# A graph-attention layer: both residuals ahead of a projection's low part, the pair's third projection one step later, the second statistics two steps earlier

## The chip, the core and the metric

The kernel runs on one core of one Trainium2 chip. Its time is the device time of one execution in microseconds; lower is better. TensorE does the matmuls and the transposes, VectorE, ScalarE and GpSimd the elementwise work, and SyncE issues every DMA.

## The reference

One layer of attention over a graph, for 8 batches of 1024 tokens, width 256, 8 heads of depth 32:

```python
q = (x @ Wq.T + bq); k = (x @ Wk.T + bk); v = (x @ Wv.T + bv)      # heads of depth 32
logits = einsum('bhqd,bhkd->bhqk', q, k) / sqrt(32)
logits = logits + log(clip(adj, 1e-8))[:, None, :, :]
attn = softmax(logits, axis=-1)
out = einsum('bhqk,bhkd->bhqd', attn, v)          # heads side by side again
out = out @ Wo.T + bo
return layer_norm(x + out, gamma, beta)           # over the 256 columns
```

## The kernel before

**Pairs and steps.** The 8192 rows of queries are worked on in 32 pairs of 128-row tiles, four pairs to a batch. A pair (its number is `g`, its place in the batch `i`) has 16 steps. Step `j` stands for one unit: one head for one of the two tiles, in the order of `ORDER`. For a unit, TensorE multiplies queries by keys into `score` (`scores`, L534), VectorE adds the logarithm of the adjacency and takes the row's extreme (`logits`, L833), ScalarE takes the exponential with the row's sum (`exponential`, L714). For 12 of the 16 units TensorE then transposes the 128x1024 tile in two halves, a and b, of four 128x128 blocks (`transposes`, L563), and ScalarE (L767), or VectorE for half a of steps 4, 5, 11 and 12 (L900), copies each half from PSUM to `probs_T`. The other four units, those of steps 0, 3, 6 and 9, are transposed in 32x32 blocks by VectorE (`turn`, L848), and 16 DMAs per pair (`regroup`, L331), which SyncE issues once the turn of step 9 is done, put the pieces in place. The turn of step 0 of the next pair waits until all 16 have landed, since it writes the buffer they read.

**Lookahead.** Each engine's program is one list in order of steps. Scores and logits run three units ahead of the step, exponentials two: at step 10 TensorE issues the scores of unit 13, VectorE the logits of 13, ScalarE the exponential of 12. `scores` needs the logits of two units before, because there are two score buffers.

**The previous pair and the next batch.** Into the same steps goes the end of the pair before: its values product (L592), its output projection at step 9 (`output_projection`, L611, four records to a tile), the residual sum on VectorE (`residual`, L872), the statistics (`statistics`, L877, and `mean_variance`, L882), and the layer norm on GpSimd. For the first seven batches, 28 pairs, so do the projections of the next batch, three to a pair at `PROJ_STEPS`. A pair at an even place of its batch projects outputs 0, 1 and 2 and one at an odd place 3, 4 and 5. Outputs 0 to 3 are channels of keys and queries: six matmuls of 512 columns (L473), then ScalarE writes the high part (`high_part`, L696), and VectorE the low part (`low_part`, L801), which needs the high part. Outputs 4 and 5 are values: twelve matmuls of 256 columns (L484), and one VectorE operation (`values_out`, L807). The third projection of a pair is output 2 (channels) or output 5 (values). The high part of output 2 goes to `proj_out0`, and waits until the stores of output 0 from that buffer have landed.

**The ring.** Transposed halves, output projections, projections and the broadcast inverses share three PSUM banks, `ring`, in one fixed order, `bank_uses`, which is also the order of TensorE's program. Before it writes a bank TensorE waits (`ring_free`) until the user three places earlier has been read out: an output projection by its residual, a projection by its low part or `values_out`, a half by its copy.

Of the kernel before, what the change touches and what calls it, by code (L numbers as in the profile page):

```python
# [29 lines left out]
QT = 2  # L30
# [30 lines left out]
NORM_STEPS = (0, 8)  # L61
OUT_STEPS = (9, 9)

PROJ_STEPS = (0, 6, 9)
OUTS_PAIR = len(PROJ_STEPS)
SPLIT_STEP = 12
assert OUTS_PAIR * PPB == OUTS * HALVES

RESID_STEPS = (9, 10)
STATS_STEPS = (10, 13)  # L70
VECTOR_TAKES_A = (4, 5, 11, 12)


def unit(j):

    return ORDER[j]
# [6 lines left out]
def turned(j):  # L83

    return unit(j)[0] in TURNED_HEADS
# [5 lines left out]
def bank_uses(g):  # L91
# [3 lines left out]
    for j in range(UNITS):  # L95
# [6 lines left out]
        if has_prev:  # L102
            order += [("out", t) for t in range(QT) if OUT_STEPS[t] == j]
        if j in PROJ_STEPS and projecting:
            order.append(("proj", PROJ_STEPS.index(j)))
        if has_cur and not turned(j):
# [4 lines left out]
def evacuator(item):  # L111

    return "vector" if item[0] == "a" and item[1] in VECTOR_TAKES_A else "scalar"
# [15 lines left out]
def bank_of(g, item):  # L129
    return PLACE[g, item] % RING  # L130


def graph_attention(nc, x, xT, adj, wqT, wkT, wvT, woT, bq, bk, bv, bo, gamma, beta, out):
# [10 lines left out]
    with ExitStack() as ctx:  # L144
# [114 lines left out]
        def straight_units(g, j):  # L259
            return (UNITS - TURNED_UNITS) * g + sum(not turned(x) for x in range(j + 1))  # L260
# [204 lines left out]
        def _(pe):  # L465
# [140 lines left out]
            def output_projection(g, t):  # L606
                if t == 0:

                    pe.wait_ge(attn_ready, QUADS * g + QUADS)
                for quad in range(QUADS):  # L610
                    mm = nc.tensor.matmul(ring[bank_of(g + 1, ("out", t))][:, 0:D], attn_T[quad][:, t * P:(t + 1) * P],  # L611
                                          wo[:, quad, :], start=(quad == 0), stop=(quad == QUADS - 1))
                mm.then_inc(out_proj_ready, 1)
# [4 lines left out]
            def attend(g, b, i, has_prev, has_cur, has_next, projecting):  # L618
                first = not has_prev
                for j in range(UNITS):  # L620
# [24 lines left out]
                    for t in range(QT):  # L645
                        if j == OUT_STEPS[t] and has_prev:
                            ring_free(g, ("out", t))
                            output_projection(g - 1, t)
                    if j in PROJ_STEPS and projecting:
                        n = PROJ_STEPS.index(j)  # L650
                        h, o = i // 2, OUTS_PAIR * (i % 2) + n
# [15 lines left out]
        def _(act):  # L667
# [56 lines left out]
            def copy_inverse(g, quad):  # L724
                act.wait_ge(inv_broadcast, QUADS * g + quad + 1)
                nc.scalar.copy(inv_bcast[quad][:], ring[bank_of(g + quad, ("inv", quad))][:, 0:PAIR]).then_inc(inv_copied, 1)

            def attend(g, b, i, has_prev, has_cur, has_next, projecting):
                for j in range(UNITS):
# [20 lines left out]
                    for half in range(2):  # L750
                        if half == 1 and j == INV_STEPS[1] and has_prev:
                            copy_inverse(g - 1, 1)
                        if half == 1 and j == INV_STEPS[0] and has_cur:
                            copy_inverse(g, 0)
                        if half == 1 and j in PROJ_STEPS and projecting:
                            n = PROJ_STEPS.index(j)
# [18 lines left out]
        def _(dve):  # L775
# [6 lines left out]
            def split_x(raw, b, h):  # L782
                n = HALVES * b + h
                dve.wait_ge(x_hi_ready, n + 1)
                hi, lo = (x_hi1, x_lo1) if raw is x_raw1 else (x_hi, x_lo)
                nc.vector.tensor_tensor(lo[:], raw[:], hi[:].bitcast(F32), ALU.subtract).then_inc(x_lo_ready, 1)  # L786
# [11 lines left out]
            def low_part(dst, hi, bank, n, o):  # L798

                dve.wait_ge(proj_hi_done, 4 * n + o + 1)  # L800
                nc.vector.scalar_tensor_tensor(dst, bank, (bk_col if o < 2 else bqs_col)[:, o % DC:o % DC + 1],  # L801
                                               hi.bitcast(F32), ALU.add, ALU.subtract).then_inc(proj_done, 1)
# [38 lines left out]
            def turn(g, j):  # L841

                head, t = unit(j)
                dve.wait_ge(probs_ready, UNITS * g + j + 1)
                if j == 0 and g > 0:

                    dve.wait_ge(regrouped, REGROUPS * g)
                nc.vector.transpose(turned_probs[:, :, TURNED_HEADS.index(head), :, t, :].rearrange("p g k r -> p k g r"),  # L848
                                    neg_logits[j % LSLOTS][:].rearrange("p (k g r) -> p k g r", k=KT, g=GROUPS)
                                    ).then_inc(turned_ready, 1)  # L850

            def inverse(g, quad):

                dve.wait_ge(probs_ready, UNITS * g + QUAD_LAST[quad] + 1)
                nc.vector.reciprocal(inv_sum[quad][:], row_sum[quad][g % 2][:]).then_inc(inv_ready, 1)  # L855

            def normalise(g, quad):

                dve.wait_ge(pv_done, QUADS * g + quad + 1)
                dve.wait_ge(inv_copied, QUADS * g + quad + 1)  # L860
                nc.vector.tensor_tensor(attn_T[quad][:], attn[:, 0:PAIR], inv_bcast[quad][:],  # L861
                                        ALU.mult).then_inc(attn_ready, 1)

            def residual(g, t, first):
                dve.wait_ge(out_proj_ready, QT * g + t + 1)
                if t == 0:

                    dve.wait_ge(x_bo_ready, g + 1)
                    if not first:

                        dve.wait_ge(normed_ready, g)
                nc.vector.tensor_tensor(resid[:, t, :], ring[bank_of(g + 1, ("out", t))][:, 0:D], x_bo[:, t, :],  # L872
                                        ALU.add).then_inc(resid_ready, 1)
# [10 lines left out]
            def attend(g, b, i, has_prev, has_cur, has_next, projecting):  # L884
                for j in range(UNITS):
                    if j in NORM_STEPS and has_prev:
                        normalise(g - 1, NORM_STEPS.index(j))
                    if has_cur:
                        head, t = unit(j)
                        for half in range(2):  # L890
                            use = ("ab"[half], j)
                            if j == 0 and not has_prev and half == 0:

                                dve.wait_ge(first_stored, 16 * 16)
                            if j in QUAD_FIRST and has_prev and half == 0:

                                dve.wait_ge(pv_done, QUADS * g + QUAD_FIRST.index(j) - 1)
                            if not turned(j) and evacuator(use) == "vector":
                                dve.wait_ge(half_b_ready if half else half_a_ready, straight_units(g, j))
                                nc.vector.tensor_copy(probs_T[head // QH][:, head % QH, half * HK:(half + 1) * HK, t * P:(t + 1) * P],  # L900
                                                      ring[bank_of(g, use)][:, :].rearrange("p (k q) -> p k q", k=HK)
                                                      ).then_inc(vector_evac, 1)
                        if turned(j):
                            turn(g, j)
                    if has_cur:
                        if j + AHEAD < UNITS:
                            logits(g, j + AHEAD)
                        elif has_next:
                            logits(g + 1, j + AHEAD - UNITS)
                    if j == SPLIT_STEP and projecting and i == 1:  # L910
                        split_x(x_raw, b + 1, 1)
                    if j == SPLIT_STEP and i == 3 and b + 2 < B:
                        split_x(x_raw, b + 2, 0)
                    if j in PROJ_STEPS and projecting:
                        n = PROJ_STEPS.index(j)
                        h, o = i // 2, OUTS_PAIR * (i % 2) + n
                        buf, bank = proj_out[o % 2], ring[bank_of(g, ("proj", n))][:, :]
                        if o < 4:
                            low_part(buf[:, 1, :], buf[:, 0, :], bank, HALVES * (b + 1) + h, o)
                        else:  # L920

                            dve.wait_ge(stored[o % 2], 16 * (STORES[-1] * (HALVES * b + h) + STORES[o // 2]))
                            values_out(buf[:, 0, :].bitcast(F32).rearrange("p (s q d) -> p s q d", s=2, q=QUADS),
                                       bank, OUTS * (HALVES * (b + 1) + h) + o + 1)
                    if j in QUAD_LAST and has_cur:
                        inverse(g, QUAD_LAST.index(j))
                    if j in RESID_STEPS and has_prev:
                        residual(g - 1, RESID_STEPS.index(j), g == 1)
                    if j in STATS_STEPS and has_prev:
                        statistics(g - 1, STATS_STEPS.index(j))  # L930
                    if j == STATS_STEPS[-1] + 1 and has_prev:
                        mean_variance(g - 1)

            over_pairs(attend)


# [91 lines left out]
```

## Time and profile before

| | us |
|---|---|
| median of 3 runs | 1253.48 (1245.76 to 1261.0) |
| the profiled execution | 1250.43 |
| its span, first to last instruction | 1248.6 |
| TensorE busy (matmul) | 1123.9, 90% |
| ScalarE busy | 1053.2, 84% |
| VectorE busy | 986.1, 79% |
| GpSimd busy | 431.4, 35% |

The span has 32 pairs of 33 to 40 us. No engine is busy all the time, and a TensorE that is shown busy need not be at its peak, so the shares alone don't tell what a step is worth; that is read from the waits of its stretch.

### The profile page before, as it was taken

The page shows a single profiled execution, that of the slowest core. Times are in us where ns is not written, and L with a number is a line of the kernel's source. Part 1 is how long each engine was busy: PE and PEld are TensorE (multiplying, and loading weights), DVE is VectorE, ACT ScalarE, POOL GpSimd, SP SyncE. Part 2 cuts the span into 40 slices and gives each one's busy share as a digit, 9 for nine tenths or more (in the row PEclk, how much of TensorE's full clock was granted, in tenths as well). Part 3 has the DMA queues.
Part 4 walks back from the last instruction along what each step waited for, and adds up shares of the span by engine and source line. Part 5 has one row for each costly group of instructions (what it writes and reads, how often), then busy time and mean ns, then how long its engine had stood idle before and what let it go on. Part 6 is the DMA issues. An engine that isn't in the chain of part 4 may idle for free.

```text
span 1248.6 us, 24996 instructions
## 1 busy us (share of the span) xinstructions
PE 1123.9 (90%) x9344; PEld 809.5 (65%) x9344; DVE 986.1 (79%) x1716; ACT 1053.2 (84%) x1876; POOL 431.4 (35%) x359
## 2 busy tenths in 40 slices
PE   5599998999989999999989999999999999989996
PEld 5366676666666666676766667666666666656664
DVE  4488887788888878788777888778788787878883
ACT  3498888888888988889888888888889898879994
POOL 2022234443134442234443233442234442144434
PEclk9699999999999999999999999999999999989999
DMA  9885788768886679956798667885778676855543
GB/s 333 306 245 161 239 245 252 219 180 251 262 276 201 195 244 274 266 181 200 247 248 277 193 200 244 251 270 161 235 241 269 209 203 211 254 177 139 141 111 93
DMA packets 157622, 277.95 MB, mean 223 GB/s; under 512 B 15680, under 2 KB 87872, under 8 KB 157504
## 3 DMA queue, kind: packets, MB, share of 16 engines
q1 hardware_dynamic: 157504, 276.36, 73.0%
q8 instruction: 76, 1.25, 0.4%
q14 instruction: 42, 0.34, 0.1%
HBM read 126.36 MB, written 82.84 MB: 168 GB/s over the span
## 4 chain that ended last, share of the span: by engine, by line
PE 35%; DVE 26%; ACT 17%; SPq 8%; DMA 7%; issue 6%; POOL 0%; DVEq 0%; POOLq 0%; ACTq 0%
DVE neg_logits L833 14%; PE attn L592 12%; PE ring L563 11%; ACT neg_logits L714 9%; SPq L331 7%; ACT probs_T L767 6%; PE score L534 5%; DMA probs_T<-turned_probs 5%; DVE turned_probs L848 5%; DVE probs_T L900 3%; PE ring L611 2%; ACT proj_out L696 2%; PE ring L473 1%; DVE proj_out L801 1%; DVE resid L872 1%
## 5 line engine op out<-in xcount | busy, mean ns | idle before, releaser
L833 DVE CUSTOM_DVE_ANT_0 neg_logits<-score,adj_log 128x1024 f32<-128x1024 f32 x512 | 617.1, 1211 | 114.9 <-PE score L534 114.9
L714 ACT ACTIVATE neg_logits<-neg_logits,neg_max 128x1024 f32<-128x1024 f32 x512 | 593.9, 1160 | 55.3 <-DVE neg_max L833 54.3
L563 PE MATMUL ring<-ident,neg_logits 128*128 128x128 f32 x3072 | 464.5, 282 | 62.0 <-DVE resid L872 33.4
L563 PEld LDWEIGHTS ring<-ident,neg_logits 128*128 128x128 f32 x3072 | 360.0, 143 | 213.0 <-issue 86.4
L767 ACT COPY probs_T<-ring 128x512 f32<-128x512 f32 x640 | 356.5, 588 | 84.0 <-PE ring L563 81.8
L534 PE MATMUL score<-k_stack,q_early 128*128 128x512 f32 x768 | 264.8, 433 | 38.4 <-DVE neg_max L833 20.6
L592 PE MATMUL attn<-probs_T,v_sb 128*32 128x256 f32 x4096 | 263.4, 387 | 0.3 <-ACT probs_T L767 0.3
L980 POOL COPY inv_wide<-inv_sum 128x256 f32<-128x256 f32 x64 | 25.5, 399 | 644.3 <-DVE inv_sum L855 644.3
L950 POOL TENSOR_SCALAR adj_log<-adj_log 128x1024 f32<-128x1024 f32 x64 | 177.5, 2775 | 103.6 <-DMA adj_log<-adj 103.6
L592 PEld LDWEIGHTS attn<-probs_T,v_sb 128*32 128x32 f32 x4096 | 114.6, 110 | 90.0 <-issue 36.1
L848 DVE STREAM_TRANSPOSE turned_probs<-neg_logits 128x1024 f32<-128x1024 f32 x128 | 158.7, 1240 | 17.2 <-DMA probs_T<-turned_probs 14.2
L534 PEld LDWEIGHTS score<-k_stack,q_early 128*128 128x128 f32 x768 | 122.5, 192 | 58.6 <-DVE neg_max L833 32.2
L900 DVE COPY probs_T<-ring 128x512 f32<-128x512 f32 x128 | 86.9, 679 | 47.7 <-PE ring L563 47.5
L714 ACT ACTIVATION_READ_ACCUMULATOR neg_logits<-neg_logits,neg_max 128x1 f32 x512 | 101.5, 198 | 0.0
L534 PE MATMUL score<-k_stack,q_late 128*128 128x512 f32 x256 | 94.8, 453 | 0.0
L967 POOL TENSOR_SCALAR normed<-resid,mean_var,rstd 128x256 f32<-128x256 f32 x64 | 78.2, 1229 | 5.7 <-POOL rstd L961 5.6
L611 PE MATMUL ring<-wo,attn_T 128*128 128x256 f32 x256 | 68.8, 392 | 3.8 <-DVE attn_T L861 0.6
L708 ACT ACTIVATE adj_log<-adj_log 128x1024 f32<-128x1024 f32 x64 | 68.3, 1066 | 0.6 <-POOL adj_log L950 0.6
L611 PEld LDWEIGHTS ring<-wo,attn_T 128*128 128x128 f32 x256 | 45.9, 189 | 22.7 <-ACT probs_T L767 15.6
L473 PE MATMUL ring<-x_hi,w_hi 128*128 128x512 f32 x112 | 47.2, 421 | 2.4 <-DVE x_lo L786 2.4
L473 PE MATMUL ring<-x_lo,w_hi 128*128 128x512 f32 x112 | 44.6, 398 | 0.0
L473 PE MATMUL ring<-x_hi,w_lo 128*128 128x512 f32 x112 | 44.1, 394 | 0.0
(59 smaller groups left out, 839.3 us busy)
## 6 DMA issues: line engine op xcount, KB each, us to landing
probs_T<-turned_probs SPq DMA_DIRECT2D x512, 128.0 KB, 4.2
adj_log<-adj SPq DMA_DIRECT2D x64, 512.0 KB, 5.9
k_stack<-k_parts SPq DMA_DIRECT2D x32, 1024.0 KB, 8.3
k_parts<-proj_out SPq DMA_DIRECT2D x56, 512.0 KB, 5.4
q_parts<-proj_out SPq DMA_DIRECT2D x56, 512.0 KB, 5.3
q_early<-q_parts SPq DMA_DIRECT2D x32, 512.0 KB, 5.0
x_raw<-xT SPq DMA_DIRECT2D x16, 512.0 KB, 4.9
q_early<-q_parts SPq DMA_DIRECT2D x32, 256.0 KB, 3.7
```

The costliest lines, as they stand in the source:

```text
L331: sp.dma_start(placed[gr * DK:(gr + 1) * DK, i, :], turned_probs[i * DK:(i + 1) * DK, gr].rearrange("p h k t r -> p (h k t r)")).then_inc( ...
L473: mm = nc.tensor.matmul(bank, wp[w][:, c, m * P:(m + 1) * P], xp[:, c, :], start=(s == 0), stop=(s == len(terms) - 1))
L534: mm = nc.tensor.matmul(score[j % 2][:, n * TOK:(n + 1) * TOK], queries[:, t * P:(t + 1) * P], k_stack[:, head, n * TOK:(n + 1) * TOK], st ...
L563: mm = nc.tensor.transpose(bank[:, k * P:(k + 1) * P], neg_logits[j % LSLOTS][:, kt * P:(kt + 1) * P], ident[:])
L592: mm = nc.tensor.matmul(attn[hh * DK:(hh + 1) * DK, 0:PAIR], v_sb[:, quad, kt, hh * DK:(hh + 1) * DK], probs, start=(kt == 0), stop=(kt == ...
L611: mm = nc.tensor.matmul(ring[bank_of(g + 1, ("out", t))][:, 0:D], attn_T[quad][:, t * P:(t + 1) * P], wo[:, quad, :], start=(quad == 0), s ...
L714: nc.scalar.activation(neg_logits[j % LSLOTS][:], neg_logits[j % LSLOTS][:], ACT.Exp, bias=neg_max[j % LSLOTS][:], scale=-1.0, accum_out=r ...
L767: nc.scalar.copy(probs_T[head // QH][:, head % QH, half * HK:(half + 1) * HK, t * P:(t + 1) * P], ring[bank_of(g, use)][:, :].rearrange("p ...
L833: nc.vector.tensor_tensor_reduce(neg_logits[j % LSLOTS][:], score[j % 2][:], adj_log[(QT * g + t) % ADJ_SLOTS][:], -1.0, NEVER, ALU.add, A ...
L848: nc.vector.transpose(turned_probs[:, :, TURNED_HEADS.index(head), :, t, :].rearrange("p g k r -> p k g r"), neg_logits[j % LSLOTS][:].rea ...
L900: nc.vector.tensor_copy(probs_T[head // QH][:, head % QH, half * HK:(half + 1) * HK, t * P:(t + 1) * P], ring[bank_of(g, use)][:, :].rearr ...
L950: nc.gpsimd.tensor_scalar(tile[:], tile[:], ADJ_MIN, None, ALU.max).then_inc(adj_clipped, 1)
```

## The change

`RESID_STEPS` goes from (9, 10) to (9, 9), and on VectorE the residuals are issued ahead of the projection's block instead of behind it. The third entry of `PROJ_STEPS` goes from 9 to 10, on TensorE, ScalarE and VectorE alike, and in the order of the ring. `STATS_STEPS` goes from (10, 13) to (10, 11); `mean_variance`, one step behind, goes from 14 to 12. No instruction is added or taken out.

```diff
-PROJ_STEPS = (0, 6, 9)
+PROJ_STEPS = (0, 6, 10)
...
-RESID_STEPS = (9, 10)
-STATS_STEPS = (10, 13)
+RESID_STEPS = (9, 9)
+STATS_STEPS = (10, 11)
...
                         split_x(x_raw, b + 2, 0)
+                    for t in range(QT):
+                        if j == RESID_STEPS[t] and has_prev:
+                            residual(g - 1, t, g == 1)
                     if j in PROJ_STEPS and projecting:
                         n = PROJ_STEPS.index(j)
...
                     if j in QUAD_LAST and has_cur:
                         inverse(g, QUAD_LAST.index(j))
-                    if j in RESID_STEPS and has_prev:
-                        residual(g - 1, RESID_STEPS.index(j), g == 1)
                     if j in STATS_STEPS and has_prev:
```

TensorE around steps 9 to 11 of an even pair, before. `ring2<-wo` and `ring0<-wo` are the output projections of the two tiles, `ring<-ident,neg_logits2` are the halves a and b of step 10, those of `neg_logits3` the halves of step 11:

```order
L611 MATMUL ring2<-wo,attn_T0 128x256 [waits attn_ready,scalar_evac]
...
L611 MATMUL ring0<-wo,attn_T0 128x256 [waits scalar_evac]
...
L473 MATMUL ring1<-x_hi,w_hi1 128x512 [waits scalar_evac]
...
L534 MATMUL score1<-k_stack,q_late 128x512 [waits logits_ready]
...
L563 MATMUL ring2<-ident,neg_logits2 128x128 [waits resid_ready,probs_ready]
...
L563 MATMUL ring0<-ident,neg_logits2 128x128 [waits resid_ready]
...
L534 MATMUL score0<-k_stack,q_late 128x512 [waits logits_ready]
...
L563 MATMUL ring1<-ident,neg_logits3 128x128 [waits proj_done,probs_ready]
...
L563 MATMUL ring2<-ident,neg_logits3 128x128 [waits scalar_evac]
```

The same place with the change:

```order
L611 MATMUL ring2<-wo,attn_T0 128x256 [waits attn_ready,scalar_evac]
...
L611 MATMUL ring0<-wo,attn_T0 128x256 [waits scalar_evac]
...
L534 MATMUL score1<-k_stack,q_late 128x512 [waits logits_ready]
...
L563 MATMUL ring1<-ident,neg_logits2 128x128 [waits scalar_evac,probs_ready]
...
L473 MATMUL ring2<-x_hi,w_hi1 128x512 [waits resid_ready]
...
L563 MATMUL ring0<-ident,neg_logits2 128x128 [waits resid_ready]
...
L534 MATMUL score0<-k_stack,q_late 128x512 [waits logits_ready]
...
L563 MATMUL ring1<-ident,neg_logits3 128x128 [waits scalar_evac,probs_ready]
...
L563 MATMUL ring2<-ident,neg_logits3 128x128 [waits proj_done]
```

Half a of step 10 no longer waits for a residual; the projection, now between the halves, waits for the first residual, and half b of step 11, not half a, for the low part (`proj_done`).

VectorE in the same stretch, before. `turn` of step 9 and the logits of 12 stand just ahead of the first row:

```order
L801 SCALAR_TENSOR_TENSOR proj_out<-ring,bqs_col,proj_out 128x512 [waits proj_hi_done]
L872 TENSOR_TENSOR resid<-ring,x_bo 128x256 [waits normed_ready,x_bo_ready,out_proj_ready]
L833 ISA neg_logits,neg_max<-score,adj_log 128x1024 [waits turned_ready,scores_ready]
L833 ISA neg_max 128x1
L872 TENSOR_TENSOR resid<-ring,x_bo 128x256 [waits out_proj_ready]
L877 BN_STATS stats<-resid 128x6 [waits resid_ready]
L900 COPY probs_T<-ring 128x4x128 [waits half_a_ready]
L833 ISA neg_logits,neg_max<-score,adj_log 128x1024 [waits scores_ready]
```

And with the change:

```order
L872 TENSOR_TENSOR resid<-ring,x_bo 128x256 [waits normed_ready,x_bo_ready,out_proj_ready]
L872 TENSOR_TENSOR resid<-ring,x_bo 128x256 [waits out_proj_ready]
L833 ISA neg_logits,neg_max<-score,adj_log 128x1024 [waits turned_ready,scores_ready]
L833 ISA neg_max 128x1
L801 SCALAR_TENSOR_TENSOR proj_out<-ring,bqs_col,proj_out 128x512 [waits proj_hi_done]
L877 BN_STATS stats<-resid 128x6 [waits resid_ready]
L900 COPY probs_T<-ring 128x4x128 [waits half_a_ready]
L833 ISA neg_logits,neg_max<-score,adj_log 128x1024 [waits scores_ready]
L833 ISA neg_max 128x1
L855 RECIPROCAL inv_sum<-row_sum_0 128x8 [waits probs_ready]
L877 BN_STATS stats<-resid 128x6 [waits resid_ready]
L900 COPY probs_T<-ring 128x4x128 [waits half_a_ready,pv_done]
```

Both residuals now stand ahead of the logits of 13, the low part behind them, and the second statistics between the logits of 14 and the copy of step 12.

ScalarE with the change; before, the high part (L696) stood one exponential earlier, between those of units 11 and 12:

```order
L714 ACTIVATE neg_logits,row_sum_0<-neg_logits,neg_max 128x1024 [waits logits_ready] x2
L767 COPY probs_T<-ring 128x4x128 [waits half_a_ready]
L696 ACTIVATE proj_out<-ring,bqs_col 128x512 [waits proj_ready,stored0]
L767 COPY probs_T<-ring 128x4x128 [waits half_b_ready]
L714 ACTIVATE neg_logits,row_sum_0<-neg_logits,neg_max 128x1024 [waits logits_ready]
```

It now stands between the copies of halves a and b of step 10. SyncE's list is the same in both kernels.

## Rows read from the trace of the kernel before

**Rows 1.** Waits over the span: engine line, released by: us in total, times, longest.
```profile
PE ring L563 <- DVE resid L872: 33.4, 45, 0.8
...
DVE proj_out L801 <- ACT proj_out L696: 23.2, 16, 1.7
...
DVE turned_probs L848 <- DMA probs_T<-turned_probs: 14.2, 9, 3.5
```

**Rows 2.** Chain that ended last, even pair 8, steps 8 to 12: start, us, what.
```profile
364.17 1.13 PE ring L611 x4
365.30 1.40 PE ring L473 x6
...
366.78 0.70 ACT proj_out L696
...
370.77 0.47 PE score L534 x2
...
372.57 0.44 PE ring L563 x4
```

**Rows 3.** VectorE in order of time, same stretch: start us, us, engine, line, operation.
```profile
363.45 1.24 DVE L848 STREAM_TRANSPOSE turned_probs<-neg_logits 128x1024 f32<-128x1024 f32 x1
364.62 1.19 DVE L833 CUSTOM_DVE_ANT_0 neg_logits<-score,adj_log 128x1024 f32<-128x1024 f32 x1
...
367.50 0.75 DVE L801 SCALAR_TENSOR_TENSOR proj_out<-ring,bqs_col,proj_out 128x512 fp32r<-128x512 f32 x1 [1.68 <-ACT proj_out L696]
368.17 0.41 DVE L872 TENSOR_TENSOR resid<-ring,x_bo 128x256 f32<-128x256 f32 x1
368.50 1.21 DVE L833 CUSTOM_DVE_ANT_0 neg_logits<-score,adj_log 128x1024 f32<-128x1024 f32 x1
...
369.97 0.42 DVE L877 BATCH_NORM_STATS2 stats<-resid 128x6 f32<-128x256 f32 x1
371.71 0.69 DVE L900 COPY probs_T<-ring 128x512 f32<-128x512 f32 x1 [1.32 <-PE ring L563]
```

**Rows 4.** TensorE at half a of step 10, same pair.
```profile
368.73 0.63 PE L563 MATMUL ring<-ident,neg_logits 128*128 128x128 f32 x4 [1.59 <-ACT neg_logits L714]
```

**Rows 5.** Odd pair 9, steps 9 to 11: chain piece, then VectorE's rows in order of time.
```profile
402.09 1.45 PE ring L484 x12
...
401.35 1.19 DVE L833 CUSTOM_DVE_ANT_0 neg_logits<-score,adj_log 128x1024 f32<-128x1024 f32 x1
...
407.77 0.69 DVE L900 COPY probs_T<-ring 128x512 f32<-128x512 f32 x1 [1.32 <-PE ring L563]
```

**Rows 6.** Busy by 4.5 us windows after the second residual, even pairs 4, 8, 26; PEclk.
```profile
220.80:225.30 4.50, 4.00 (x18) 3.46 (x19) 2.60 (x8) 3.06 (x6) 0.00 (x0) 0.64 1.06 248
...
369.60:374.10 4.50, 3.99 (x44) 3.07 (x44) 3.18 (x9) 3.68 (x7) 0.38 (x1) 1.00 1.05 248
...
1043.70:1048.20 4.50, 4.05 (x18) 3.46 (x19) 2.40 (x6) 2.86 (x6) 0.00 (x0) 0.62 0.95 245
```

**Rows 7.** VectorE's turns: step 0 after pair 8; steps 9, 0 of pair 10; after pair 7.
```profile
382.72 1.24 DVE L848 STREAM_TRANSPOSE turned_probs<-neg_logits 128x1024 f32<-128x1024 f32 x1
...
436.32 1.24 DVE L848 STREAM_TRANSPOSE turned_probs<-neg_logits 128x1024 f32<-128x1024 f32 x1
457.23 1.23 DVE L848 STREAM_TRANSPOSE turned_probs<-neg_logits 128x1024 f32<-128x1024 f32 x1
...
346.06 1.25 DVE L848 STREAM_TRANSPOSE turned_probs<-neg_logits 128x1024 f32<-128x1024 f32 x1 [1.25 <-DMA probs_T<-turned_probs]
```

**Rows 8.** SyncE's last eight regroups of pair 8, and all regroups' landing times.
```profile
370.83 4.96 SPq L331 DMA_DIRECT2D probs_T<-turned_probs  x8
...
DMA to landing us min/median/max: 2.2/4.2/9.6
```

**Rows 9.** SyncE's stores of output 0 in pair 8, and all such stores' landing times.
```profile
353.61 1.09 SPq L339 DMA_DIRECT2D k_parts<-proj_out  x2
...
DMA to landing us min/median/max: 2.7/5.5/14.0
```

## The prediction

> **What bounds the kernel now.** I read the waits over the span first, then the chain that ended last, then the engines in order of time around steps 9 to 11, then the same stretch in every pair. No engine is full, and one wait stands out for this change: TensorE stands before transposes until a residual is done, 45 times, 33.4 us in all, and VectorE before the low part until the high part is done, 23.2 us [rows 1]. The chain runs through this place in an even pair: output projections, then the six matmuls of the projection, the high part, the low part, the first residual, the logits of 13, the second residual, and only then half b of step 10 and all that follows [rows 2, 3]. So the residuals, two sums of 0.41 us, are late because they are queued behind a low part that has to wait 1.68 us for ScalarE [rows 3], and half a of step 10 stands 1.59 us for the bank that the first residual empties [rows 4]. Then the copy of half a of step 11 stands 1.32 us on VectorE [rows 3]. In an odd pair there is no high part, but the order is the same and the copy stands 1.32 us there too [rows 5].
>
> **The even pairs (13: numbers 2 to 26).** I lay out pair 8 anew from its own rows. A row's start to the next one's start is 0.06 to 0.08 us less than its duration, and from a VectorE end to a waiting transpose 0.1 us pass; I use both.
> - TensorE is done with the output projections at 364.17 + 1.13 = 365.30 [rows 2]. The scores of 13 take 0.47, half a 0.44 [rows 2], and nothing holds them: 366.2.
> - VectorE ends the logits of 12 at 365.8 [rows 3]. Both output projections are there, so the residuals run at once: the first to 366.25, the second to 366.6 (0.41 and about 0.35).
> - The projection waits for the first residual and starts at 366.35; 1.40 [rows 2] brings 367.75. Half b needs the second residual, long done: 368.2. Scores of 14: 368.7. Half a of step 11: 369.1, readable some 0.2 later.
> - ScalarE needs the logits of 12, then 1.2 for the exponential and 0.5 for the copy of half a, which ends before the projection does. High part from 368.0, 0.70 [rows 2]; VectorE's low part from 368.7.
> - VectorE meanwhile did the logits of 13 (366.6 to 367.75), stands about 1.0 for the high part, and does the low part (0.75, to 369.4) and the statistics (0.35, to 369.75) [rows 3]. The copy of half a starts then, against 371.71 [rows 3]: **1.95 us earlier**.
> - What is late next: half b of step 11 stands for the low part until 369.6, about 0.5. It ends at 370.05, the scores of 15 at 370.5, half a of step 12 from there; before, that half started at 372.57 [rows 2]. So TensorE also gains 2.0.
> 13 x 1.95 = 25.4 us.
>
> **The odd pairs.** Pair 9: output projections done at 402.09 [rows 5]; scores and half a to 403.0; logits of 12 end at 402.5 [rows 5], so the first residual ends at 403.0 and the projection starts at 403.15. With 1.45 [rows 5] it ends at 404.6, then half b, scores, half a of step 11: 405.95, readable at 406.15. `values_out` (about 0.7) and the statistics are over at 405.9. The copy starts at 406.15 against 407.77 [rows 5]: 1.6 us. But odd pairs come in two kinds. In the second of a batch (7 pairs, 1 to 25) the gain goes on: 7 x 1.6 = 11.2 us. In the fourth (7 pairs, 3 to 27) the next pair's first turn already stands for the regroup DMAs, as at 346.06 with 1.25 us; such waits are 14.2 us in nine cases [rows 1, 7], seven of them these. The regroups start from the turn of step 9, ahead of the change, so all that is saved behind it is added to that wait. I count 0; the bounds are 0 and 7 x 1.6 = 11 us, if the DMAs land earlier because earlier pairs are over sooner.
>
> **Other parts.** The second statistics (0.42 us with its gap 0.35 [rows 3]) now delay the copy of step 12 and the logits of 15 by 0.35, covered by TensorE, whose queue is full there and does not need the logits of 15 for two more steps; uncovered it is 13 x 0.35 = 4.6 us. The mean and variance come two steps sooner, which frees GpSimd sooner, and nobody waits for it: 0. Pair 0 has no residuals, and there the projection moves from beside the turn into the path: a loss of some 0.3 us, bounded by 1.4. The last four pairs project nothing; both residuals ahead of the logits of 13 move 0.35 of VectorE without changing its sum: 0, bound 0.35 each. SyncE's list is unchanged; it comes to the store of the third projection only when the last regroup is issued, at 375.8 [rows 8], far behind the low part in either kernel.
>
> **The clock.** In nine of the thirteen even pairs the granted clock falls to half just behind this stall, as after pair 4 and pair 26; pairs 2, 6, 8 and 20 keep 1.00 [rows 6]. It falls behind a stretch in which TensorE stood 1.59 and then 0.76 us. The price: from the turn of step 9 to the next turn, pair 8 takes 382.72 - 363.45 = 19.27 us and pair 10, with the fall, 457.23 - 436.32 = 20.91 [rows 3, 7], 1.64 more. In the new order TensorE stands about 0.6 us there in place of 2.35. No odd pair, which stands 1.6, has a fall, so I take all nine away: 9 x 1.64 = 14.7. In return the waits in the fourth pairs grow by 1.6 to 2.5 - 5 us, as long as the stalls that had falls; I add three falls there, 4.9. Net 9.8 us.
>
> The Trainium skill (TensorE: Matmul & The Clock Gate, Part 1: The HAM clock gate) says that "the default state is throttled, and activity releases the throttle". By that rule too the nine falls would go with the idle time.
>
> **Sum.** 25.4 + 11.2 - 0.3 + 9.8 = 46 us off the profiled execution of 1250.4, so 1204; the median of the runs, 1253.5, is 3 us above that execution, so the forecast is **1207 us**.
>
> **The rivals.**
> - *The clock falls stay* (0.18). They come at fairly even distances, and could be due to something else than this stall. Then only 36 us are gained, and three more falls in the fourth pairs cost 5: 1217 to 1222. Against it: each of the nine comes in the microseconds behind the stall, none behind the shorter one.
> - *The regroup DMAs become the bound in more pairs* (0.12). In pair 8 the last regroup is issued by 375.8 and lands 4.2 later in the median, 380.0 or somewhat after [rows 8], and the turn comes at 382.72 [rows 7]: slack of 2 to 2.7, and the change uses 1.95. If landings are 2 us later, or shorter pairs push more traffic together, the first pairs of the batches lose all their gain (6 x 1.95 = 12) and the others a part (14 pairs by 0.7 = 10): 1225 to 1232.
> - *The low part does not come sooner, and what is saved at TensorE is lost at VectorE* (0.06). The projection is now serial with everything on TensorE. If ScalarE's turn-round of exponential, copy and high part takes 1.5 us longer than I lay out, an even pair gains 0.4 and an odd one still 1.6; with the falls kept: 1253 - 5 - 11 + 5 = 1242, within 1%.
> - *Slower: the stores of output 0* (0.03). ScalarE's high part of output 2 waits until they have landed, and now the copy of half b, the exponential of 13, and by way of the low part VectorE's copy and the logits of 14 are queued behind it. Issued at 353.61, landing up to 14.0 later [rows 9] is 367.6, just ahead of 368.0. If they landed at 371.7 (18 us), the high part would stand 3.7 in each even pair, which gains 1.95: 13 x (3.7 - 1.95) = 23 lost, less the 11 of the odd ones, gives 1265. An even pair loses once they land after 369.9. Against it: no high part waits for a DMA today, and the wait comes later in the new order.
> - *More than forecast* (0.11): no falls at all, also not those that are there behind two of the regroup waits, and half of the fourth pairs' bound gained: 46 + 5 + 3 + 5 = 59, 1194.
>
> **The numbers.** The forecast itself, 1200 to 1214, has 0.50. Range: from 1194 up to the DMA rival, 1193 to 1229; outside are part of that rival and the last two of the four that cost time. About 1% is what this kernel's runs, 1245.76 to 1261.0, can tell from no change. Faster by over 1%: forecast, clock, DMA rival and more-than-forecast, 0.91; within 1%: 0.06; slower: 0.03.
>
> **What would show each step.** In an even pair the copy of half a of step 11 some 5 us behind the end of the turn of step 9, now 7.0; no wait of L563 for L872 left, one of about 0.1 of L473 for L872, one of 0.5 of L563 for L801. The wait of the low part for the high part at about 1.0 in each even pair. The wait of L848 for the regroup DMAs up from 14.2 by 11 to 13 us, in the same seven pairs, and small ones in the first pairs of batches. No clock below 1.00 in the windows of rows 6. The prediction is wrong if the low part stands over 2 us, if the waits for regroups grow by over 20 us, or if the falls of the clock are as many as before.

## The result, and the profile after

The changed kernel takes 1216.99 us (median of 4 runs, 1207.57 to 1225.77) against 1252.88 for the kernel before; the ratio is 0.9687, 95% interval 0.9591 to 0.9782. The ratio leaves out the slow run of 1225.77, which is over 1.5% above the fastest. Its profiled execution took 1214.08 us, with a span of 1212.3 against 1248.6. The forecast was 1207 us, within 1200 to 1214, and 46 us less than the profiled execution of before; it became 36, and the median lies 3 us above those bounds. All that follows by pairs is read from one execution of each kernel, while runs of one kernel differ by 12 us and more, so a difference of two or three microseconds in one row of the table by pairs says little.

**The even pair.** VectorE in order of time in pair 8 of the changed kernel; it answers to [rows 3]:

```profile
360.89 1.23 DVE L848 STREAM_TRANSPOSE turned_probs<-neg_logits 128x1024 f32<-128x1024 f32 x1
362.05 1.18 DVE L833 CUSTOM_DVE_ANT_0 neg_logits<-score,adj_log 128x1024 f32<-128x1024 f32 x1
...
363.17 0.74 DVE L872 TENSOR_TENSOR resid<-ring,x_bo 128x256 f32<-128x256 f32 x2
363.84 1.21 DVE L833 CUSTOM_DVE_ANT_0 neg_logits<-score,adj_log 128x1024 f32<-128x1024 f32 x1
...
366.10 0.75 DVE L801 SCALAR_TENSOR_TENSOR proj_out<-ring,bqs_col,proj_out 128x512 fp32r<-128x512 f32 x1 [1.05 <-ACT proj_out L696]
366.77 0.42 DVE L877 BATCH_NORM_STATS2 stats<-resid 128x6 f32<-128x256 f32 x1
367.10 0.67 DVE L900 COPY probs_T<-ring 128x512 f32<-128x512 f32 x1
```

Both residuals run as soon as the logits of 12 are done. The low part waits 1.05 us, not 1.68, and the copy of step 11 follows the statistics without the idle 1.32 it had. From the end of the turn (362.12) to the copy it is 4.98 us; before it was 371.71 - 364.69 = 7.02 [rows 3]. TensorE now stands once, at half b of step 11, for the low part:

```profile
366.91 0.65 PE L563 MATMUL ring<-ident,neg_logits 128*128 128x128 f32 x4 [0.29 <-DVE proj_out L801]
```

Over the whole span no transpose waits for a residual any more; before it was 33.4 us [rows 1]. The low part's wait for the high part went from 23.2 us [rows 1] to 15.1:

```profile
DVE proj_out L801 <- ACT proj_out L696: 15.1, 14, 1.3
```

**The odd pair.** The same engine in pair 9; it answers to [rows 5]:

```profile
396.32 1.24 DVE L848 STREAM_TRANSPOSE turned_probs<-neg_logits 128x1024 f32<-128x1024 f32 x1
...
400.88 0.69 DVE L807 TENSOR_TENSOR proj_out<-ring,bv_row 128x512 f32<-128x512 f32 x1 [0.39 <-PE ring L484]
401.49 0.42 DVE L877 BATCH_NORM_STATS2 stats<-resid 128x6 f32<-128x256 f32 x1
402.14 0.69 DVE L900 COPY probs_T<-ring 128x512 f32<-128x512 f32 x1 [0.24 <-PE ring L563]
```

The copy starts 4.58 us behind the end of the turn (397.56).

**The clock.** Busy times and granted clock (the third figure from the end) in windows of the changed kernel: two behind the second residual of even pairs 8 and 26, of thirteen in which the clock stays at 1.00, and then two of the seven windows that start with the first turn behind a fourth pair:

```profile
363.40:367.90 4.50, 4.20 (x26) 3.18 (x24) 3.45 (x8) 4.11 (x8) 0.00 (x0) 1.00 1.07 355
1006.40:1010.90 4.50, 4.20 (x25) 3.18 (x24) 3.44 (x8) 4.11 (x8) 0.00 (x0) 1.00 1.06 287
...
341.70:349.70 8.00, 5.64 (x48) 3.06 (x49) 6.41 (x9) 3.81 (x7) 7.84 (x7) 0.58 0.61 199
...
917.50:925.50 8.00, 5.64 (x60) 3.75 (x61) 7.28 (x10) 5.90 (x10) 7.66 (x8) 1.00 0.62 232
```

The nine falls of [rows 6] are gone, but behind six of the seven fourth pairs the clock is at its lower level for a while, as behind pair 7 at 341.70; only the one at 917.50 is free of it. Before there were two. Some of the new falls last longer than those of before, so the mean granted clock over the span is 0.972 in both profiled executions.

**The waits for the regroups**, from the changed kernel's table of waits and its row for the turn behind pair 7; the first answers to [rows 1], the second to [rows 7]:

```profile
DVE turned_probs L848 <- DMA probs_T<-turned_probs: 35.4, 13, 5.5
...
341.64 1.25 DVE L848 STREAM_TRANSPOSE turned_probs<-neg_logits 128x1024 f32<-128x1024 f32 x1 [5.51 <-DMA probs_T<-turned_probs]
```

14.2 us became 35.4. Behind pair 7 the turn stands 5.51 us in place of 1.25.

**Where the time went.** I cut both traces at the start of the turn of step 0 and the end of the turn of step 9 of each pair. Differences in us, summed over the pairs of one place:

| pairs | step 0 to step 9 | step 9 to the next step 0 | forecast, both |
|---|---|---|---|
| first of a batch (6) | +7.9 | -14.1 | -18.3, and +4.9 of falls |
| second (7) | -0.5 | -12.2 | -11.2 |
| third (7) | -0.5 | -21.9 | -21.9 |
| fourth (7) | 0.0 | +3.7 | 0 |
| all else | | +1.4 | +0.3 |

(All else is pair 0, pairs 28 to 31, head and tail of the span. The forecasts are 1.95 a pair and 1.64 a fall: four of the nine falls were in first pairs, five in third.)

### The profile page after: what moved, and what is told of

The parts are those of the page before. It is cut to its first block, busy times and chain, and to the rows that moved or that the text cites. A ratio compares the mean times of both kernels' runs of the same rounds, so it can differ in the third digit from the quotient of the medians.

```text
span 1212.3 us, 24996 instructions
## 1 busy us (share of the span) xinstructions
PE 1117.1 (92%) x9344; PEld 804.9 (66%) x9344; DVE 979.9 (81%) x1716; ACT 1051.1 (87%) x1876; POOL 431.2 (36%) x359
## 3 DMA queue, kind: packets, MB, share of 16 engines
q8 instruction: 76, 1.25, 0.4%
## 4 chain that ended last, share of the span: by engine, by line
PE 39%; DVE 22%; ACT 14%; SPq 10%; DMA 10%; issue 5%; POOL 0%; DVEq 0%; POOLq 0%; ACTq 0%
PE attn L592 13%; PE ring L563 11%; DVE neg_logits L833 10%; SPq L331 8%; DMA probs_T<-turned_probs 8%; ACT neg_logits L714 7%; PE score L534 7%; ACT probs_T L767 5%; DVE turned_probs L848 5%; DVE probs_T L900 3%; PE ring L611 2%; PE ring L473 2%; DVE proj_out L801 2%; PE ring L484 2%; ACT proj_out L696 1%
## 5 line engine op out<-in xcount | busy, mean ns | idle before, releaser
L563 PE MATMUL ring<-ident,neg_logits 128*128 128x128 f32 x3072 | 457.1, 278 | 11.2 <-DVE proj_out L801 7.1
L592 PE MATMUL attn<-probs_T,v_sb 128*32 128x256 f32 x4096 | 269.0, 393 | 0.4 <-ACT probs_T L767 0.4
L848 DVE STREAM_TRANSPOSE turned_probs<-neg_logits 128x1024 f32<-128x1024 f32 x128 | 158.6, 1239 | 38.7 <-DMA probs_T<-turned_probs 35.4
```

What stands on the lines that cost most here:

```text
L563: mm = nc.tensor.transpose(bank[:, k * P:(k + 1) * P], neg_logits[j % LSLOTS][:, kt * P:(kt + 1) * P], ident[:])
L592: mm = nc.tensor.matmul(attn[hh * DK:(hh + 1) * DK, 0:PAIR], v_sb[:, quad, kt, hh * DK:(hh + 1) * DK], probs, start=(kt == 0), stop=(kt == ...
```

## The experiments

Each is stated against the kernel it starts from. "Turn to logits" is the time from the end of the turn of step 9 to the start of the logits of 14, the median over even pairs 2 to 26 and over odd pairs 1 to 27; "falls" are those of the clock behind even pairs' steps 9 to 11, and those around the first turn of a pair; "fourth pairs' wait" is what the turns behind the seven fourth pairs stood for regroups. All three are read from the one profiled execution of each kernel. Each ratio is to runs of the kernel before that were made beside that kernel's own; their medians were 1254.45 us for the residuals only, the projection only, the statistics back and the thin key load, 1249.43 for order only and step only, and 1254.46 for the rest.

| kernel | median, us | ratio to before (95%) | span | turn to logits, even / odd | falls | fourth pairs' wait |
|---|---|---|---|---|---|---|
| before | 1252.88 | | 1248.6 | 8.20 (7.62 without a fall) / 6.96 | 9 + 2 | 13.4 |
| changed | 1216.99 | 0.9687 (0.9591, 0.9782) | 1212.3 | 5.58 / 5.19 | 0 + 7 | 29.4 |
| residuals only | 1215.26 | 0.9691 (0.9648, 0.9734) | 1213.5 | 5.54 / 4.98 | 0 + 8 | 34.6 |
| projection only | 1251.96 | 0.9971 (0.9935, 1.0007) | 1250.9 | 7.33 / 6.60 | 4 + 6 | 23.2 |
| statistics back | 1214.83 | 0.9708 (0.9659, 0.9757) | 1213.7 | 5.58 / 5.18 | 0 + 7 | 29.9 |
| order only | 1247.08 | 0.9982 (0.9941, 1.0022) | 1243.5 | 7.30 / 6.62 | 6 + 5 | 17.7 |
| step only | 1228.81 | 0.9830 (0.9781, 0.9878) | 1220.7 | 6.66 / 5.99 | 0 + 6 | 19.8 |
| changed, thin key load | 1173.39 | 0.9368 (0.9318, 0.9419) | 1172.7 | 5.58 / 5.19 | 0 + 1 | 0.4 |
| changed, key load late | 1183.48 | 0.9434 (0.9397, 0.9470) | 1182.0 | 5.58 / 5.19 | 0 + 2 | 0.0 |
| changed, key load cut | 1172.11 | 0.9357 (0.9323, 0.9390) | 1169.8 | 5.58 / 5.19 | 0 + 0 | 1.1 |
| before, key load cut | 1232.20 | 0.9835 (0.9799, 0.9870) | 1228.9 | 8.07 / 6.96 | 8 + 0 | 0.0 |
| residuals only, key load cut | 1167.41 | 0.9305 (0.9273, 0.9337) | 1161.7 | 5.54 / 4.97 | 0 + 0 | 0.1 |

### Which part of the change does it

**Residuals only** (against the changed kernel):

```diff
-PROJ_STEPS = (0, 6, 10)
+PROJ_STEPS = (0, 6, 9)
-STATS_STEPS = (10, 11)
+STATS_STEPS = (10, 13)
```

> The residuals alone: both at step 9 ahead of the low part, the third projection stays at step 9 and the statistics at 10 and 13. Theory A (what costs is the residuals' place behind the low part; the projection's move is of no account): in an even pair TensorE goes on after the projection without a stop, the low part still waits for the high part, but the copy of half a of step 11 comes about 7.0 - 2.0 = 5.0 us behind the turn of step 9, in an odd pair about 5.1; the span falls by about 36 us like the changed kernel's, 1212, and the falls of the clock behind the even pairs go. Theory B (the projection must also leave step 9, since its low part holds the logits of 13): the even pairs gain at most 1 us each, the span is about 1230.

VectorE in this kernel's pair 10:

```profile
430.95 1.24 DVE L848 STREAM_TRANSPOSE turned_probs<-neg_logits 128x1024 f32<-128x1024 f32 x1
...
433.23 0.75 DVE L872 TENSOR_TENSOR resid<-ring,x_bo 128x256 f32<-128x256 f32 x2
434.99 0.75 DVE L801 SCALAR_TENSOR_TENSOR proj_out<-ring,bqs_col,proj_out 128x512 fp32r<-128x512 f32 x1 [1.01 <-ACT proj_out L696]
435.65 1.22 DVE L833 CUSTOM_DVE_ANT_0 neg_logits<-score,adj_log 128x1024 f32<-128x1024 f32 x1
...
437.13 0.68 DVE L900 COPY probs_T<-ring 128x512 f32<-128x512 f32 x1
```

VectorE still waits a microsecond for the high part, now with the logits of 13 behind it, and the copy still starts 4.94 us behind the turn. TensorE meanwhile runs on through the scores and both halves of step 10, since their banks are free. In even pairs theory A holds to the tenth of a microsecond; in odd ones the copy comes even sooner, 4.36 us behind the turn where about 5.1 was expected. Theory B falls: the residuals' place gives the whole gain.

**Projection only** (against the kernel before):

```diff
-PROJ_STEPS = (0, 6, 9)
+PROJ_STEPS = (0, 6, 10)
```

> The third projection alone at step 10, residuals at 9 and 10 behind it, statistics at 10 and 13. Theory A: half b of step 10 now waits for the second residual, which is queued behind the low part, so an even pair gains 0.3 us, an odd one 0.2, the clock still falls behind even pairs (TensorE stands about 2 us in one piece), span 1244 to 1249. Theory B: the projection's move is what counts, span about 1225.

7.33 is as expected, 6.60 is 0.36 less than before where 0.2 was expected, and the ratio's interval holds 1. The span, 1250.9, is above the 1244 to 1249 that I expected. Only four falls are left behind even pairs, but waits for regroups and the falls at turns grew, so the span did not gain. In every even pair TensorE stands once, 1.96 us, at half b of step 10. The same place in odd pair 9:

```profile
415.17 0.65 PE L563 MATMUL ring<-ident,neg_logits 128*128 128x128 f32 x4 [1.19 <-DVE resid L872]
```

**Statistics back at 10 and 13** (against the changed kernel):

```diff
-STATS_STEPS = (10, 11)
+STATS_STEPS = (10, 13)
```

> The changed kernel with the second statistics back at step 13 (mean and variance at 14). If the statistics' place is of no account, as predicted, the time is that of the changed kernel, 1212 +- 2 of span, and the stretch from the logits of 14 to the next turn stays at 10.4 to 10.5 us. If it costs: each pair is up to 0.35 us faster here, 10 us of span.

Nothing differs by more than the runs of one kernel do. From the logits of 14 to the next turn an even pair takes 10.48 us in both; with the residuals only, which differs from this kernel in the projection's step alone, it takes 10.16. So those 0.3 us belong to the projection at step 10, not to the statistics.

**Order only and step only** (both against the kernel before). The first puts the residuals' block ahead of the projection's and keeps steps 9 and 10; the second sets `RESID_STEPS = (9, 9)` and leaves the block behind the projection's.

> The kernel before, with only the residuals' block put ahead of the projection's block on VectorE; steps stay 9 and 10. The first residual is then free at once, but the second still stands behind the logits of 13, and these behind the low part, and half b of step 10 needs the second. Theory A in full (both residuals must be out of the low part's way): about 0.3 us a pair from the turn of step 9 to the logits of 14, that is 7.3 in even and 6.6 in odd pairs, falls of the clock behind even pairs still there, since TensorE still stands about 2 us: span 1240 to 1246. Rival (the first residual's order alone carries the gain): 5.5 and 5.0 us, span 1213.

> The kernel before, with both residuals at step 9 but still behind the projection's block. Both end before the logits of 13, but only after the low part: 7.6 - 1.3 = 6.3 us in even pairs and 7.0 - 1.0 = 6.0 in odd ones, so two thirds of the gain behind the turn. TensorE stands once for about 1.6 us in an even pair in place of 1.59 and 0.76: if it is the idle time behind which the clock falls, most of the nine falls go, span about 1225; if falls need only the first piece, they stay and the span is about 1235.

TensorE around step 10 of even pair 2, of the first kernel and then of the second:

```profile
142.76 0.60 PE L563 MATMUL ring<-ident,neg_logits 128*128 128x128 f32 x4
145.56 0.66 PE L563 MATMUL ring<-ident,neg_logits 128*128 128x128 f32 x4 [2.20 <-DVE resid L872]
```

```profile
142.93 1.06 PE L563 MATMUL ring<-ident,neg_logits 128*128 128x128 f32 x8 [1.59 <-ACT neg_logits L714]
```

With the order alone, half a runs at once and half b stands 2.20 us: the wait has only moved one place on, and almost nothing is gained, as expected. With the step alone there is one stop of 1.59 us ahead of both halves (the row names ScalarE, but the exponential of unit 10, which these halves need, had long been done; the later of the two releasers that they need is the first residual, over at about 142.8). The gain there is 0.96 and 0.97 us a pair against one without a fall, where 1.3 and 1.0 were expected. And no even pair has a fall: with the nine gone, the median is 20.6 us below the one of its own runs of before, 1249.43.

### Where the rest of the gain went

The fourth pairs wait for regroups that are issued behind the load of the next batch's keys of heads 2 and 3, 1 MB. **Thin load** (against the changed kernel):

```diff
-                        load_k(1, b + 1)
+                        sp.dma_start(k_stack[0:4, 2:4, :].bitcast(F32),
+                                     k_dram[0:4 * P, (b + 1) * N:(b + 2) * N]
+                                     .rearrange("(p h) t -> p h t", h=QH)[0:4, 2:4, :]).then_inc(k_loaded[1], 16)
```

This kernel leaves out the rest of those keys, so what it returns is not the layer's output; only its time is of use.

> The changed kernel, but in the fourth pair of each batch the load of the keys of heads 2 and 3 for the next batch, which SyncE issues just ahead of the regroups, brings only 4 partitions in place of 128 (32 kB in place of 1 MB): those keys are left out. Theory C (the regroups of the fourth pairs land late because the DMA engines are full of that batch's loads): the waits of the first turn for the regroups fall from 29.4 us in the seven fourth pairs to about 10 to 15, the falls of the clock behind them from six to three or fewer, and the time falls by about 15 to 25 us, to 1190 to 1200 of span. Rival (the regroups are bound by SyncE's issue of sixteen DMAs of 0.6 us each and a fixed latency): the waits stay at 25 or more and the time at 1210.

Theory C holds, and by more than I expected: the waits go to 0.4 us, and 40 us of span go. 29.5 of them are in the fourth pairs behind step 9, and 8.7 in the first pairs up to step 9, where the falls were. The rival, SyncE's issue as the bound, is out. The changed kernel between the end of the turn of step 9 of pair 7 and the next turn; the last two figures are the busy share of the DMA engines and the GB/s that they moved:

```profile
320.43:341.64 21.21, 18.08 (x160) 13.68 (x158) 13.22 (x28) 18.13 (x31) 4.38 (x5) 1.00 1.01 248
```

The DMA engines are full all the while. An estimate from this row: at 248 GB/s, 1 MB takes 4.2 us, and 29.5 us in seven pairs are 4.2 us each. So the regroups come later by about the time that the megabyte ahead of them takes.

**Key load late** (the same megabyte, `load_k(1, b + 1)` behind `regroup(g, 3)`):

> The changed kernel with the same 1 MB of keys of heads 2 and 3, but issued by SyncE behind the sixteen regroups of the fourth pair in place of ahead of them. Theory C (the megabyte ahead of the regroups is what makes them late): the first turn waits for regroups about as little as with the thin load, 0.4 us in the seven fourth pairs, but the keys now land about 21 us behind the turn of step 9 and TensorE needs them about 17 us behind it, for the scores of unit 4; it stands some 4 us there, seven times, and the clock may fall: about 1200 of span. Rival (any load of that size near the regroups delays them): waits for regroups stay over 20 us and the span is 1212 or more.

The regroups come in time, so it is the place in the queue that matters. The expected new wait is there, but it is smaller than I thought: 10.5 us in eight cases, one of which, 1.1 us, is at the start of the program in the other kernels too, where seven of some 4 us were expected. From this kernel's table of waits:

```profile
PE score L534 <- DMA k_stack<-k_parts: 10.5, 8, 4.5
...
DVE turned_probs L848 <- DMA probs_T<-turned_probs: 6.8, 9, 1.9
```

**Key load cut in two**, on the changed kernel, on the kernel before and on the residuals only:

```diff
                     load_k(2, b + 1)
+                    load_k_one(2, b + 1, k_loaded[1])
...
                     load_q_early(g + 1)
-                    if last_of_batch:
-                        load_k(1, b + 1)
...
                     if last_of_batch:
+                        load_k_one(3, b + 1, k3_loaded)
                         load_k(3, b + 1)
```

`load_k_one` loads one head, 512 kB; TensorE waits for `k3_loaded` at step 10. The first batch's load is cut in the same way.

> The changed kernel with that load cut in two: head 2 (512 kB) as soon as its last scores are done, with the load of heads 4 and 5, and head 3 (512 kB), which the next batch needs only at step 10, behind the regroups with heads 6 and 7. Theory C: waits for regroups in fourth pairs fall from 29.4 to 10 us or less, at most three falls of the clock, span about 1180, with no new wait of TensorE for keys. Rival (half a megabyte ahead is enough to keep the regroups late): waits near 20 us, span about 1200.

> The kernel before the change with the same cut of the key load. Theory C: only its own 13.4 us of waits in the fourth pairs and the two falls behind them can go, span about 1234, with the nine falls behind the even pairs' stall left. Then the change is worth 1234 - 1180 = about 54 us on top of the cut, against 36 without it: what the fourth pairs swallow, 7 x 1.75 = 12 us, and the falls they cause, 8 us, come back. Rival: the change is worth the same 36 us with and without the cut.

> The residuals alone (projection at step 9, statistics at 10 and 13) with the same cut of the key load. If the residuals' place is all that the change brings, the span is that of the changed kernel with the cut, within 4 us; if the projection's move has a share that was hidden by the regroups so far, it is 8 us or more longer.

From the table of waits of the changed kernel with the cut, whose lines lie ten further down:

```profile
PE score L544 <- DMA k_stack<-k_parts: 1.1, 1, 1.1
...
DVE turned_probs L858 <- DMA probs_T<-turned_probs: 6.9, 8, 1.5
```

All of the load's cost is gone (the one wait for keys is at the start of the program). The change is worth 1232.2 - 1172.1 = 60 us with the cut, 36 without; 54 with it had been expected. By place of pair, the spans' 59 us are 11.1 in the fourth pairs, where the changed kernel alone had lost 3.7; 15.7 in first, 12.5 in second, 20.8 in third pairs. With the cut the residuals alone are 8.1 us of span shorter than the whole change (4.7 us in the medians, whose intervals overlap). That is neither of the outcomes that I had named, within 4 us or 8 us longer. By place of pair it is 1.9 us less in second pairs, 2.6 in third and 2.6 in fourth, 1.3 more in first pairs, whose next turns stand longer for regroups, and 2.4 less in pairs 0 and 28 to 31 and at the two ends. Behind step 9 a pair without a wait for regroups is 0.2 us shorter if odd and 0.37 if even; that much is the cost of the projection's move, seen in the traces; what the 8.1 us differ from it comes and goes with waits. This kernel, 1167.41 us, beats both the kernel before (by 7%) and the changed one:

```profile
span 1161.7 us, 25036 instructions
...
PE 1099.1 (95%) x9344; PEld 798.0 (69%) x9344; DVE 982.0 (85%) x1716; ACT 1044.2 (90%) x1876; POOL 431.7 (37%) x359
...
PEclk9599999999999999999999999999999999999998
```

## Why the prediction was right or wrong

- **What bounds the kernel**: right. The residuals behind the low part were the wait, and taking them out of its way is the gain, 2.04 us in an even pair; the two halves of that edit, tried alone, give 0.3 and 1.0.
- **Even pairs, 1.95 us**: 2.04 measured. The low part's wait, about 1.0 forecast, is 1.05. TensorE's wait for the low part, 0.5 forecast, is 0.29 in pair 8.
- **Odd pairs, 1.6 us**: 1.77, the one small step that came out better. In the second pairs of batches all of it arrived, 12.7 us for 11.2.
- **Statistics, 0**: right, by the kernel with them put back.
- **The projection's move**: the prediction laid it out as a part of the gain, in one schedule with the residuals, and named no share. It has none: the residuals alone give 5.54 and 4.98 us against 5.58 and 5.19, and the move costs 0.2 us in an odd pair and about 0.35 in an even one, which the regroups' waits hid in the time. This was a gap in the working: the layout with the projection left in place was never made.
- **The clock, nine falls away**: right; none of thirteen even pairs has one. The rule of the Trainium skill quoted ahead (TensorE: Matmul & The Clock Gate, Part 1) fits what the kernels show in their thirteen even pairs: nine falls before, and eight before with the key load cut, where TensorE stands 1.59 and 0.76 us close together; six where it stands 2.20 (order only), four where it stands 1.96 (projection only), none where it stands once for 1.59 (step only) or for 0.29 (changed).
- **The clock in return, three more falls of 1.64**: under-sized. Falls behind fourth pairs went from two to six, and first pairs lost 7.9 us up to step 9 against 4.9. Their number was guessed and their cost taken from another place; four of the six last twice as long there, as at 341.70, where the window lacks 0.42 of 8 us of clock, 3.4 us, and those of [rows 6] 0.36 of 4.5, 1.6. Net, that makes 14.7 - 7.9 = 6.8 us by the clock where 9.8 was forecast.
- **Fourth pairs, 0**: wrong in its size, on the other side of the bounds, which I had set at 0 and a gain of 11. The regroups landed later, and these pairs lost 3.7, of which 2.5 in pair 7 alone. I had taken it that what leads up to the regroups stays as it was. The same DMAs now come in a shorter span, which may be the reason; no run shows it. What is shown is what held the gain back: with the key load cut these pairs give 11.1 us, the whole of the upper bound.
- **First pairs, 1.95 and the falls, 18.3 together**: 14.1. The slack of 2 to 2.7 us was used up, and the next turns stood 3.6 us for regroups. This is the DMA rival, in part: it took about 4 us where it said 12.
- **Waits for regroups**: up by 21 us, where 11 to 13 was forecast and over 20 was named as a sign of being wrong. That sign was there, and what it stood for, the fourth and first pairs' terms, is what the forecast had too high. The sum, 36 in place of 46, is 3.0 + 3.7 + 4.2 = 10.9 from the clock and the fourth and first pairs, less 2.0 that second and third pairs gave more, and 1.1 more that were lost in all else.

**The other rivals.** The time alone, 1217 us, would also fit the first rival, in which the clock falls stay (1217 to 1222); the traces rule it out, since none of the nine is left. The low part's longest wait is 1.3 us, so it did not come late, and no high part of output 2 waits for a DMA, so the stores of output 0 cost nothing.

What is still open: why the first pairs' regroups land so much later that the slack is gone, and whether the 4.2 us that a key load costs are its transfer alone, as the estimate above has it; no run measured a regroup's transfer by itself.

## What to carry to other kernels

An operation of 0.4 us that frees a shared buffer should not be queued behind one that waits for another engine. If there are two such operations, both have to be ahead: with one ahead and one behind, an even pair gained 0.3 us here, with both together but still behind 1.0, with both ahead 2.0. Lay out each part of a change alone before it is credited with a share: here one of three parts carried all, and one cost a little. When a stretch is made faster, ask which wait it runs into next: here 24 us of a gain of 60 vanished into a DMA wait that cost only 13 us before, and moving one load in the queue gave all of it back.

## What was unexpected of the hardware

- The clock followed where TensorE stood. Making the stall shorter moved the falls from behind the even pairs (nine to none) to the turns behind the fourth pairs (two to six), where waits had grown from 13.4 to 29.4 us; with those waits gone too (key load cut), no fall is left between the start-up and the end of the span, and the mean clock goes from 0.972 to 0.987.
- The place of one 1 MB load among 128 kB transfers in one queue decided 40 us of 1212: seven loads, each worth 5.7 us of span, 4.2 of it in the fourth pair's wait, in a stretch in which the DMA engines were full (share 1.01), and 1.2 in the next pair up to step 9, where the clock had fallen.
